# First neighbour sum of a graph and experts kernel: two chunks' products share one PSUM bank, and the engines count pairs

### What is the reference?

```python
def _L0_gnn_ref(x, W1, b1, W2, b2, edge_index):
    N, E, D_IN, D_OUT = (3125, 100000, 256, 256)
    dst = edge_index[0]
    nbr = edge_index[1]
    n = x.shape[0]
    agg = jax.ops.segment_sum(x[nbr], dst, num_segments=n)
    cnt = jax.ops.segment_sum(jnp.ones((nbr.shape[0],), x.dtype), dst, num_segments=n)
    mean = agg / jnp.maximum(cnt, 1.0)[:, None]
    return x @ W1.T + b1 + mean @ W2.T + b2
...
edge_index = jnp.stack([src, dst])      # 53,125 edges
x = x + _L0_gnn_ref(_layernorm(x, axis=-1), ...)
x = x + _L0_ffn_ref(_layernorm(x, axis=-1)[None], ...)[0]
x = x + _L1_gnn_ref(_layernorm(x, axis=-1), L1_gnn_W, L1_gnn_a, src, dst)
x = x + _L1_ffn_ref(_layernorm(x, axis=-1)[None], ...)[0]
```

### What was edited?

Each bank now takes the products of two chunks, in its two halves of 256 floats. TensorE waits for `added` once for a pair, and only the second product of a pair raises `summed`; VectorE still makes two additions of 256 floats for a pair, and only the second raises `added`. All counts that were in chunks are in pairs. The number of banks stays 5, which is ten chunks. The number of matmuls, additions, gathers and their sizes stay.

```diff
@@ sync
                 for n, part in enumerate(bring):
-                    sp.wait_ge(summed, SLOTS * (n + 1))
+                    sp.wait_ge(summed, SLOTS // 2 * (n + 1))
                     part(sp)
@@ tensor
+                        pair = (SLOTS // 2) * i + s // 2
                         if s % 2 == 0:
                             pe.wait_ge(g.landed[s // 2], 32 * i + 32)
-                        pe.wait_ge(added, k + 1)
-                        pe.sem_inc(tick, 1)
-                        last = nc.tensor.matmul(ps[s % banks][:, 0:D], pick[h][:, s % HALF, :], g.rows[s], start=True, stop=True)
-                        last.then_inc(summed, 1)
+                            pe.wait_ge(added, pair + 1)
+                            pe.sem_inc(tick, 1)
+                        last = nc.tensor.matmul(ps[s // 2 % banks][:, s % 2 * D:(s % 2 + 1) * D], pick[h][:, s % HALF, :], g.rows[s], start=True, stop=True)
+                        if s % 2 == 1:
+                            last.then_inc(summed, 1)
                         if s % HALF == HALF - 1:
-                            pe.wait_ge(summed, k + 1)
+                            pe.wait_ge(summed, pair + 1)
                             pe.sem_inc(g.freed, 1)
@@ vector
                         if j == 0:
-                            ve.wait_ge(summed, k + 2)
+                            ve.wait_ge(summed, k // 2 + 1)
                         mine = acc[:, bass.ds(tile * D, D)]
-                        nc.vector.tensor_tensor(mine, mine, ps[(s + j) % banks][:, 0:D], ALU.add).then_inc(added, 1)
+                        last = nc.vector.tensor_tensor(mine, mine, ps[s // 2 % banks][:, j * D:(j + 1) * D], ALU.add)
+                    last.then_inc(added, 1)
...
-                ve.wait_ge(added, banks + Q)
+                ve.wait_ge(added, banks + Q // 2)
```

### What does the profiler show before the change?

The page is one execution under the profiler, slowest core; times in us unless marked ns, Lnnn a source line. Parts: engine busy times, 40 slices in busy tenths (PEclk is TensorE's granted clock), DMA queues, the critical chain, the costliest instruction groups (busy, mean ns, idle before and its releaser), DMA issues. The chain is left out here.

```text
span 3071.5 us, 60350 instructions
## 1 busy us (share of the span) xinstructions
PE 2177.0 (71%) x15045; PEld 1791.5 (58%) x15046; DVE 1633.8 (53%) x4124; ACT 1448.1 (47%) x3571; POOL 1399.4 (46%) x1397
## 2 busy tenths in 40 slices
PE   4889744445444589999657677777777598859991
PEld 3756432333332479999535566666666477639990
DVE  8899722222222643333455555655655787873436
ACT  6789622323232343433364444444444588643335
POOL 0000365656565223333135555555655199735550
PEclk9989966767676789999877777777887699979995
DMA  2300154323232511111315555555656288572223
GB/s 100 126 15 22 53 171 135 116 83 89 83 90 82 129 46 34 38 36 36 113 67 172 166 176 166 170 177 169 182 175 160 72 275 268 177 277 87 70 68 135
DMA packets 182513, 368.87 MB, mean 120 GB/s; under 512 B 30426, under 2 KB 67716, under 8 KB 182126
## 3 DMA queue, kind: packets, MB, share of 16 engines
q1 hardware_dynamic: 118489, 208.65, 20.0%
q0 software_dynamic: 53760, 148.67, 18.1%
q10 hardware_dynamic: 10133, 9.97, 1.0%
HBM read 275.35 MB, written 91.83 MB: 120 GB/s over the span
## 5 line engine op out<-in xcount | busy, mean ns | idle before, releaser
L830 POOL DMA_INDIRECT weightsL_w<-y_gnn,all_slot_dst x440 | 421.6, 958 | 408.1 <-PEq L899 158.4
L830 POOL DMA_INDIRECT scores_rows<-h_gnn,all_slot_dst x440 | 430.5, 978 | 370.3 <-ACT scores_ends L2131 230.5
L920 PE MATMUL sum_ps<-weightsL_w 128*128 128x256 f32 x880 | 316.8, 521 | 346.9 <-issue 218.2
L920 PEld LDWEIGHTS sum_ps<-weightsL_w 128*128 128x128 f32 x880 | 214.9, 260 | 448.8 <-issue 412.7
L935 DVE TENSOR_TENSOR sums_acc<-sums_acc,sum_ps 128x256 f32 x440 | 185.2, 421 | 479.6 <-remote 285.4
L2072 PE MATMUL scores_diff_ps<-scores_minus,scores_node 128*128 128x128 bf16 x2640 | 353.0, 247 | 67.7 <-issue 67.5
L2072 PEld LDWEIGHTS scores_diff_ps<-scores_minus,scores_node 128*128 128x128 bf16 x2640 | 289.6, 124 | 121.8 <-issue 96.1
L890 ACT ACTIVATE weightsL_w<-all_count_f,all_slot_src 128x128 f32<-128x128 f32 x440 | 133.8, 388 | 455.1 <-PEq L924 404.8
L1528 PE MATMUL expertsL_hid_ps<-sums_acc,expertsL_w 128*128 128x128 f32 x2816 | 335.9, 276 | 3.8 <-DVE sums_acc L1599 2.8
L1579 ACT ACTIVATE sums_acc<-expertsL_hid_ps,expertsL_b 128x128 f32<-128x128 f32 x704 | 197.6, 372 | 299.1 <-PE expertsL_hid_ps L1528 246.4
L1528 PEld LDWEIGHTS expertsL_hid_ps<-sums_acc,expertsL_w 128*128 128x128 f32 x2816 | 325.7, 193 | 4.4 <-issue 4.2
(11 more groups left out here) (436 smaller groups left out, 4302.0 us busy)
## 6 DMA issues: line engine op xcount, KB each, us to landing
saved_gnn<-scores_rows SPq DMA_DIRECT2D x220, 264.0 KB
sum_rows<-saved_gnn SPq DMA_DIRECT2D x220, 264.0 KB, 3.1
weightsL_w<-in_L_ffn_W SPq DMA_DIRECT2D x16, 1024.0 KB
weightsL_w<-in_L_ffn_w SPq DMA_DIRECT2D x32, 512.0 KB, 9.2
scores_lanes<-slot_lanes SPq DMA_DIRECT2D x44, 320.0 KB
sort_low_b<-low_lanes SPq DMA_DIRECT2D x32, 416.0 KB, 3.5
weightsL_w<-ys_L SPq DMA_DIRECT2D x6, 1280.0 KB, 11.6
weightsL_w<-y_gnn,all_slot_dst POOLq DMA_INDIRECT x440
```

The lines of the kernel that those rows point to most:

```text
L830: pool.indirect_dma_start(out=self.rows[s] if isinstance(self.rows, list) else self.rows[:, s, :], out_offset=None, in_=table[:, :], in_of ...
L920: last = nc.tensor.matmul(ps[s % banks][:, 0:D], pick[h][:, s % HALF, :], g.rows[s], start=True, stop=True)
```

### How fast was the old version?

| | before |
|---|---|
| time, median of 3 runs (lowest to highest) | 3077.75 us (3067.9 to 3085.03) |
| the profiled execution: time, span | 3073.24 us, 3071.5 us |
| granted TensorE clock, mean | 0.823 |
| PE, PEld busy | 71%, 58% |
| DVE, ACT, POOL busy | 53%, 47%, 46% |
| first to last product of the first sum (L920) | starts from 372.3 to 1031.5 us |

### What was expected?

The prediction took VectorE's own time, 185 + 285 + 124 = 595 us, to bound the first sum of 659 us; saving 55 of the 70 us waiting on products gave 3078 - 55 = 3023 us, predicted as 3025 us, range 3005 to 3068.

### Did it help?

Run time went down by 1.5%.

| | before | after |
|---|---|---|
| time, median of 4 runs each (lowest to highest) | 3081.39 us (3067.9 to 3089.47) | 3036.6 us (3022.5 to 3046.42) |
| ratio to before, 95% interval | | 0.9848 (0.9807 to 0.9890) |
| the profiled execution: time, span | 3073.24, 3071.5 us | 3046.42, 3044.7 us |
| first sum, first to last addition | 659.4 us | 615.7 us |
| granted TensorE clock, mean | 0.823 | 0.833 |

The account below looks back on a forecast made before the run.

Parts of the forecast that it names:

- The change moves no work: First sum: the work stays the same; TensorE is only let run ten chunks ahead through a VectorE stop.
- TensorE stands behind VectorE's stops, so the half is freed late: First sum: during a stop TensorE fills its five banks and stands, so GpSimd idles, 122 us in all.
- The half is freed while GpSimd still gathers the other; GpSimd then no longer sets the pace: First sum after the change: GpSimd needs 550 us, and VectorE's own 595 us is what is left.
- The remote stops are VectorE's own: First sum: VectorE's 285 us of remote stops come from tile numbers it reads or its written-out code arriving.
- The most to be had is the 70 us of waiting on products, four fifths of it: First sum: VectorE's 70 us wait on TensorE's products bounds the gain; about a fifth remains, so 55 us less.
- Handing over by pairs holds nobody up: First sum: coarser handover holding TensorE up was called unlikely; slower by over 0.5% got 0.04.
- The strongest rival, stops of a fixed pace: First sum: code or tile numbers arrive at fixed pace, stage stays 659 us, kernel 3078 us; within 0.5% got 0.16.

### Why was the prediction right, and where its steps failed?

The prediction was 3025 us (3005 to 3068), 53 to 55 us less than before, with faster at 0.80. Measured were 3036.6 us and 44.8 us less. The direction and the range held. That the size came out near was luck: the saving was worked out from a wait that gave 11 us, under a limit that doesn't exist.

**The main cause.** The first sum is paced by GpSimd. In each of 22 turns it makes 20 gathers in a row (24.85 us), then waits until TensorE has freed the ten slots of the turn's first half, and starts again 0.27 us later. VectorE meanwhile stops up to 10 us for signals of products that TensorE's records show as done long before, and those stops end about when the gathers do or a few us later. In the kernel before, that freeing came 5.63 us after the last gather, because the tenth chunk's bank was freed only by the fifth chunk's addition, behind VectorE's stop, and TensorE then had chunks left to multiply. Ten chunks ahead, everything is multiplied when the stop ends, and the freeing comes after 3.52 us. The difference of 2.11 us, 21 times, is 44.3 us, and the first sum became 43.7 us shorter (659.4 to 615.7 us); GpSimd's waiting fell by 43 us (122.2 to 79.0). That it is the lead was shown on one chip: with pairs and shared banks kept and the lead cut from ten chunks to four (the kernel before had five), the kernel went from 3050.1 to 3118.4 us and the first sum from 625.1 to 690.2 us.

**"The change moves no work": right.** The 440 additions take 421 ns each and 185 us in all in both traces.

**"TensorE stands behind VectorE's stops, so the half is freed late": right.** With TensorE held to four chunks ahead, and pairs and shared banks kept, the freeing came 7.0 us after the last gather and the first sum took 690.2 us; with six ahead 4.97 us and 648.2 us.

**"The half is freed while GpSimd still gathers the other; GpSimd then no longer sets the pace": wrong, and this is the step that failed.** I put GpSimd at 550 us for 440 gathers and took VectorE's 595 us as the limit. The products were indeed done in time: the tenth chunk's ended 8.1 us before the last gather. But TensorE's signal of it came 11.6 us after the product (by the modelled ends), so the half was freed only behind the gathers, in each turn. A turn is then 24.84 + 3.52 + 0.27 = 28.6 us, and GpSimd still waited 79 us. With the gathers of every second half left out from the second turn on, the turns fell to 17.0 us and the kernel after to 2814.4 us (one execution).

**"The remote stops are VectorE's own": wrong.** They fell by 49 us with the change, although VectorE does the same additions and the same readings. With the tile numbers read only once they stayed (618.2 us in the kernel after, 656.6 us in the kernel before, for the first sum). With half of the gathers left out they fell from 236 to 24 us, with all of VectorE's code still there. So 185 + 285 + 124 = 595 us was no floor for VectorE: the same three terms are 185 + 236 + 140 = 561 us in the kernel after.

**"The most to be had is the 70 us of waiting on products, four fifths of it": wrong as a term.** That row went from 70.3 to 59.4 us. The term was 55 us and this row gave 11. What the change saves is read from GpSimd's wait for the half, which fell by 43 us.

**"Handing over by pairs holds nobody up": nothing spoke against it, but its price was not measured apart.** With pairs and one chunk more ahead than before the kernel took 3076.5 us, and the kernel before 3109.8 us on the same chip. With pairs and one chunk less ahead it took 3118.4 us, and the kernel before 3115.7 us there. Ten ahead without pairs wasn't run.

**The strongest rival, stops of a fixed pace that leave 3078 us:** the measured 3036.6 us is against it, and so are the remote stops, which fell from 236 to 24 us with half of the gathers left out.

The gain isn't one number. On another chip the kernel before took 3115.7 us and the kernel after 3050.1, which is 65.6 us less. There VectorE's stop before the second pair ended 3.3 us after the last gather instead of 1.1 in the kernel before, which freed the half 1.3 us later per turn (6.93 us); the kernel after, which has nothing to multiply behind the stop, freed it 0.3 us later (3.85 us).

What stays open: why TensorE's signals come late while GpSimd gathers, why the second pair's came later on the other chip, and where the 20 us lie that the kernel before gained from reading its tile numbers once (3109.8 to 3089.9 us on one chip).

### What carries over to other kernels?

In a ring of engines, find the engine whose busy run plus the wait behind it makes up the whole turn, and read the worth of a change from what lies between that run's end and its next start. The total waits of an engine further down the ring say how long it stood, not what the ring would take without them: here 70 us of such a wait hardly changed and another engine's 43 us paid. Where slots are given back in groups (ten chunks here) and the buffer between two engines is shorter than a group, the group's last product has to wait for an addition. Here that put 2 us between the fifth addition and the freeing in each turn, so size the lead by the group. Compare on one chip: the first sum of the kernel before was 28 us longer on one chip than on another, that of the kernel after 9 us, and with four chunks ahead it was the same on two.

### What did the runs show of the hardware?

TensorE's signals can come long after its products. In the turn of the kernel after shown above, the last product before the stop ended by the records at 624.7 us. But the sequencer's wait for that product's own signal ended at 636.7 us, 12 us later, within 0.1 us of the end of VectorE's wait on the same semaphore. The ends of matmuls in these records are modelled, but three pairs' signals within 0.15 us (636.54, 636.61 and 636.66 us in the trace's semaphore updates) can't be three pairs being multiplied then, as the four matmul records of one pair take 0.9 to 2.05 us. In the kernel after, in every turn but the first, TensorE's wait for the signal of the first half's last product ended 8.4 to 13.0 us after that product; for the second half it was never more than 1.7 us. TensorE multiplies the first half while GpSimd is in the midst of its 20 gathers, and the second half of the turn before at their start. In all nine traces with all gathers, VectorE's addition of the third pair started 3.3 to 4.7 us after the last gather's end on average. Products that ended behind the gathers were signalled at once: in the kernel before, the tenth chunk's ended 5.5 us after the last gather, and the half was freed 0.1 us later. With ten gathers in a row the second pair's lateness fell from 8.9 to 0.8 us, and the first pair's from 4.4 to 3.7 us only. It is shown, by one execution of each kernel, that with fewer gathers the signals come earlier; by what path the gathers hold them up wasn't, nor whether it is the length of the run or the number of gathers in a turn.
